# Skip term on ScalarE, the sum of squares by four one-column products, the root ahead of the next row's product

### What is the reference?

```python
xh = xBC[..., :D_INNER].reshape(B, L, NHEADS, HEADDIM)
...
y = _ssd(xh * dt[..., None], dt * A, Bm, Cm)
y = y + xh * D[None, None, :, None]                 # the skip term
y = y.reshape(B, L, D_INNER)
y = y * jax.nn.silu(z)
y = y * jax.lax.rsqrt(jnp.mean(y * y, axis=-1, keepdims=True) + EPS) * norm_w
return jnp.einsum('ble,ed->bld', y, w_out)
```

### Which lines change?

The skip term `xd` is made by four ScalarE copies with a scale per partition, right after the row's `tanh`, and no longer by one GpSimd product. GpSimd's two additions over `gT` go; TensorE sums the four quarters with four products of one column that accumulate in `A[0]`. These products now stand ahead of the wait for the next row's `xdt` and of the product with `w_out`. On GpSimd the power of a row now stands ahead of the next row's `scaled`. Both tables for the loop have new numbers.

```diff
                     pool.tensor_tensor(v3(xdec, NH), v3(xdt, NH), bc(dec_last[:, :].unsqueeze(2), P, NH, HD),
                                        ALU.mult).then_inc(xdec_made.sem, 1)
-                    if r:
-                        pool.wait_ge(*yg_made(blk, r - 1))
-                    pool.tensor_tensor(v3(xd, DI // P), xs[:, 0:DI // P, r * P:(r + 1) * P],
-                                       bc(mam_c[:, C_D:C_D + DI // P].unsqueeze(2), P, DI // P, P),
-                                       ALU.mult).then_inc(xd_made.sem, 1)
-
-                pool.wait_ge(*xs_made(blk, XM - 1))
+
                 scaled(0)
...
                     yield
                     yield
-                    pool.wait_ge(*sq_made(blk, r))
-                    pool.tensor_tensor(v3_(gT[:, 0:2 * P], 2), v3_(gT[:, 0:2 * P], 2), v3_(gT[:, 2 * P:4 * P], 2), ALU.add
-                                       ).then_inc(pool_sq, 1)
-                    pool.wait_ge(pool_sq, blk * B + (r + 1))
-                    pool.tensor_tensor(gT[:, 0:P], gT[:, 0:P], gT[:, P:2 * P], ALU.add).then_inc(sq_sum.sem, 1)
                     if r < B - 1:
-                        scaled(r + 1)
                         yield
                     pool.wait_ge(*var_made(blk, r))
                     pool.tensor_tensor(yst[:, 1:2], yst[:, 0:1], minus_half[:, :], ALU.pow).then_inc(root_made.sem, 1)
+                    if r < B - 1:
+                        scaled(r + 1)
                     yield
...
                     act.wait_ge(*z_raw(blk, r))
                     act.activation(tz[:, :], A[1][:, :], ACT.Tanh).then_inc(z_tanh.sem, 1)
+                    for m in range(DI // P):
+                        last = act.activation(xd[:, m * P:(m + 1) * P], xs[:, m, r * P:(r + 1) * P], ACT.Copy,
+                                              scale=mam_c[:, C_D + m:C_D + m + 1])
+                    last.then_inc(xd_made.sem, 1)
...
                     pe.wait_ge(*yg_made(blk, r))
+                    pe.wait_ge(*sq_made(blk, r))
+                    for m in range(DI // P):
+                        last = pe.matmul(A[0][:, 0:1], gT[:, m * P:(m + 1) * P], ones[:, 0:1], start=(m == 0), stop=(m == 3))
+                    last.then_inc(var_raw.sem, 1)
                     if r < B - 1:
 
                         pe.wait_ge(*xdt_made(blk, r + 1))
                     for m in range(DI // P):
                         pe.matmul(A[2][:, D:2 * D], yg[:, m * P:(m + 1) * P], w_out[:, m, :], start=(m == 0), stop=(m == 3))
-                    pe.wait_ge(*sq_sum(blk, r))
-                    pe.matmul(A[0][:, 0:1], gT[:, 0:P], ones[:, 0:1], start=True, stop=True).then_inc(var_raw.sem, 1)
                     for k in range(KD):
                         last = pe.matmul(A[2][:, k * P:(k + 1) * P], h[:, k, t], ident[:, :], start=True, stop=True)
                     last.then_inc(out0_raw.sem, 1)
...
-AHEAD0 = [3, 6, 7, 0, 3, 3, 0, 1, 0, 3, 10,
-          0, 0, 0, 0,
-          1, 2, 1, 1,
-          0, 0, 1, 4,
-          4, 2, 4]
-AHEAD1 = [1, 8, 5, 4, 2,
+AHEAD0 = [2, 7, 6, 0, 4, 3, 1, 0, 1, 2, 10,
+          0, 0, 0, 1,
+          0, 2, 1, 1,
+          0, 0, 3, 5,
+          3, 0, 4]
+AHEAD1 = [2, 6, 5, 6, 1,
           3, 3, 2, 0, 3, 0, 0,
-          5, 0, 1, 0, 1, 0, 1,
+          4, 1, 1, 0, 1, 0, 1,
           1, 1, 0, 0, 0, 0, 1,
-          3, 4, 3, 3, 0, 1]
+          3, 4, 3, 3, 1, 0]
```

More of the change, by code:

```diff
@@ L272, in program @@
         pool_chain = one("pool_chain")
-        pool_sq = one("pool_sq")
         set_dve = one("set_dve")
@@ L329, in program @@
         sq_made = signal("sq_made", B)
-        sq_sum = signal("sq_sum", B)
         var_raw = signal("var_raw", B)
```

### Where does the old version spend its time?

How to read it: one execution, slowest core, us unless ns; L and a number is a source line. 1 busy time by engine, 2 the same in 40 slices (tenths; PEclk the granted TensorE clock), 3 DMA queues, 4 the chain that set the end, 5 groups by cost and what they waited for, 6 DMA issues and landing times.

```text
span 1958.7 us, 29423 instructions
## 1 busy us (share of the span) xinstructions
PE 1630.5 (83%) x10188; PEld 1169.2 (60%) x10188; DVE 1306.5 (67%) x3448; ACT 735.2 (38%) x1278; POOL 329.9 (17%) x379
## 2 busy tenths in 40 slices
PE   4676966697998889897998889897998889898868
PEld 4463654466665666566665666666665666565646
DVE  4774784368866787668866787658865787645542
ACT  0314411262343624452443624352343624334332
POOL 1131240003300232003400232003300232000000
PEclk8787997699999999998998999989998899998979
DMA  5120100001000110001000110001000110000000
GB/s 221 35 100 11 52 17 1 11 2 52 17 12 13 30 39 12 11 6 49 17 12 13 30 39 12 3 11 52 17 12 13 30 39 1 3 10 1 1 11 12
DMA packets 63790, 50.26 MB, mean 26 GB/s; under 512 B 4098, under 2 KB 62484, under 8 KB 62868
## 3 DMA queue, kind: packets, MB, share of 16 engines
q1 hardware_dynamic: 63636, 48.20, 7.7%
HBM read 42.95 MB, written 5.24 MB: 25 GB/s over the span
## 4 chain that ended last, share of the span: by engine, by line
PE 50%; DVE 28%; issue 10%; ACT 9%; POOL 2%; DMA 0%; DVEq 0%; SPq 0%; ACTq 0%; POOLq 0%
PE F L1562 9%; PE F L1586 8%; PE A L1345 7%; PE F L1345 3%; PE F L1605 3%; DVE area_s L1032 3%; PE A L1431 2%; PE A L1496 2%; DVE xs L1090 2%; PE A L1505 2%; PE A L1487 2%; DVE xd L1011 2%; ACT hT L687 2%; ACT u_ring L818 1%; PE F L1618 1%
## 5 line engine op out<-in xcount | busy, mean ns | idle before, releaser
L1586 PEld LDWEIGHTS F<-ffn_w,u_ring 128*128 128x128 f32 x2688 | 348.1, 200 | 95.7 <-issue 61.9
L1586 PE MATMUL F<-ffn_w,u_ring 128*128 128x128 f32 x2688 | 370.4, 287 | 20.2 <-DVE rt L1187 13.3
L1562 PE MATMUL F<-gl,ffn_w 128*128 128x512 f32 x672 | 347.1, 643 | 33.8 <-ACT u_ring L818 21.0
L818 ACT ACTIVATE u_ring<-F,ffn_c 128x512 f32<-128x512 f32 x336 | 224.6, 689 | 191.3 <-PE F L1562 188.7
L1562 PEld LDWEIGHTS F<-gl,ffn_w 128*128 128x128 f32 x672 | 121.8, 203 | 161.8 <-issue 93.6
L1237 DVE SCALAR_TENSOR_TENSOR fo<-F,gates,fo 128x128 f32<-128x128 f32 x448 | 125.6, 342 | 80.6 <-PE F L1586 77.8
L1345 PE MATMUL A<-hT,w_in 128*128 128x128 f32 (+1 forms) x704 | 159.1, 377 | 0.0
L577 POOL TENSOR_TENSOR area_v<-tails,ones 128x12 f32<-128x12 f32 x48 | 15.0, 312 | 719.0 <-ACT hT L687 709.1
L1345 PEld LDWEIGHTS A<-hT,w_in 128*128 128x128 f32 x704 | 100.6, 203 | 37.3 <-issue 37.2
L643 POOL TENSOR_TENSOR x<-gate_bc,out_bias 128x1024 f32<-128x1024 f32 x24 | 59.2, 2468 | 276.4 <-DVE x L982 227.1
L1345 PE MATMUL A<-lin_w,hT 128*128 128x512 f32 (+1 forms) x256 | 91.0, 498 | 16.6 <-DVE ygq L1162 16.2
(11 more groups left out here) (244 smaller groups left out, 3016.8 us busy)
## 6 DMA issues: line engine op xcount, KB each, us to landing
area_v<-decays SPq DMA_DIRECT2D x24, 512.0 KB, 3.7
eb<-decays SPq DMA_DIRECT2D x64, 128.0 KB, 3.0
ffn_w<-in_ffn_w SPq DMA_DIRECT2D x2, 3208.0 KB, 16.5
x<-in_x SPq DMA_DIRECT2D x8, 512.0 KB, 4.3
ygq<-decays SPq DMA_DIRECT2D x8, 512.0 KB, 4.2
out<-x SPq DMA_DIRECT2D x8, 512.0 KB, 3.1
xs<-in_wmod SPq DMA_DIRECT2D x1, 1536.0 KB, 8.2
ffn_w<-in_wmod SPq DMA_DIRECT2D x1, 1536.0 KB, 15.4
```

The lines of the kernel that those rows point to most:

```text
L818: act.activation(u[j % RING][:, :], F[j % 2][:, :], ACT.Gelu, bias=ffn_c[y][:, col:col + 1]).then_inc(u_made[y].sem, 1)
L1562: pe.matmul(F[j % 2][:, :], w[:, c0:c0 + P], gl[:, :], start=True, stop=True).then_inc(hid_raw[y].sem, 1)
L1586: last = pe.matmul(F[2 + n % 2][:, t], u[j % RING][:, t], w[:, c0:c0 + L], start=(j == js[0]), stop=(j == js[-1] and not shared))
```

### How long did it take before?

| what | value |
|---|---|
| time, median of 3 runs | 1957.52 us (1955.28 to 1958.95) |
| profiled execution: time / span | 1960.38 us / 1958.7 us |
| TensorE matmul busy | 1630.5 us, 83% |
| VectorE busy | 1306.5 us, 67% |
| ScalarE busy | 735.2 us, 38% |
| GpSimd busy | 329.9 us, 17% |
| chain that ended last | PE 50%, DVE 28%, issue 10%, ACT 9%, POOL 2% |
| mean granted TensorE clock | 0.923 of full |

### Faster or slower?

Change in run time: +2.1%.

The changed kernel takes 1998.82 us (median of 4 runs, 1995.98 to 2004.15) against 1958.24 us before (4 runs). The ratio is 1.021, with a 95% interval of 1.0188 to 1.0232: 40.6 us slower.

What follows compares the result with a forecast made beforehand. The prediction saw engines waiting on each other in a ring in the first attention's rows, TensorE nearly full. From 1957.5 us, 28 gained less about 14 given back made 1943 us, 8 times in 10 between 1925 and 1961.

Steps and rivals of the forecast that it cites:

- Nothing for the tables: The new numbers in both interleaving tables were counted at zero in the forecast sum.
- 14 us given back by code: About 14 us of the 28 us gain lost again to TensorE's added work and expert activations that start later.
- A row gains 0.9 us, 28 us at most: First attention's rows: VectorE no longer waits for the root, 0.48 + 0.41 us a row, over 32 rows.
- the one weight load: The one-column product's weight load, about 0.41 us; without it ahead, the identity products were to end that much earlier.
- 39 us of TensorE's work: Four one-column products instead of one: 1.2 us more a row over 32 rows, free where TensorE waits for `xdt`.
- ACT gains 1.1 us a row, mostly into idle time: Four ScalarE pieces of about 0.28 us a row, mostly fitting idle time but able to hold up an expert's activation.
- The way to the slower side: TensorE has no gaps there: 39 us paid, 28 us back, about 1968 us; slower by over 0.2% had chance 0.16.
- the two terms: TensorE's 39 us of added one-column products, against the 28 us gained by taking the root off VectorE's wait.

### Why was the prediction wrong?

The prediction was 1943 us, a gain of 14 us, and 1998.82 us was measured. The main cause is one line of the new table `AHEAD0`, that of a block's third row, which went from `0, 0, 1, 4` to `0, 0, 3, 5`. It puts two more expert slots ahead of the next row's transposes, and the first of them needs a routing row (the router's scores) that VectorE makes only behind its scans. TensorE stopped there 3.59 us instead of 1.62 us in a block of the middle, with the row's own work behind the stop, and ran near half clock behind it; the table orders six of the eight blocks. With that line alone put back the changed kernel took 1954.70 us, 44 us less; with that line alone in the old kernel it took 1988.31 us, 28 us more; and with the line left in place but the routing row made earlier on VectorE it took 1959.83 us.

- **"Nothing for the tables" was the step that failed.** The prediction counted 28 us of gain and 14 us given back by code, and put the tables at zero without a reason, where what each moved slot waits for had to be read. Both new tables on the old code cost 24 us, nearly as much as the whole gain that was counted. The line could be read from the trace: before, TensorE waited 1.62 us for the routing row right behind 2.8 us of transposes and `z` products (943.74 to 946.52). Moving those products behind the wait takes away what filled it and leaves a wait of 4.4 us in all (943.74 to 948.14); with the line alone in the old kernel the stop was 4.28 us. In the changed kernel it was 3.59 us, as VectorE's scans ahead of the routing row were 0.7 us shorter. The other new lines of the tables helped: the changed code took 1966.37 us with both old tables and 1954.70 us with all new lines but this one.
- **Idle time and clock were lost together, in both kernels.** From the second to the fourth row's power of a middle block TensorE was idle 2.83 us at full clock before, 4.60 us at a mean clock of 0.86 after, and 5.50 us at 0.89 in the old kernel with the line alone. As the clock has two levels, 1.2 and 2.4 GHz, this is an estimated 2 × (1 − 0.86) × 32.83 = 9.2 us at the lower one after, worth up to 4.6 us of full-speed work, and 7.1 us, worth up to 3.6, with the line alone. About 6 of the 9 us and half of the 7 lie right behind the stop, the rest at the fourth row's product with `w_out`. With the added idle time, 1.77 and 2.67 us, that covers the 6.25 and 5.87 us by which the stretch grew. With the line put back or the routing row made earlier the stretch ran at 1.00 and took 26.61 and 26.67 us. What the stop would have cost at full clock was not tried; nor is it settled why the line costs 44 us in the new code and 28 in the old, as the stretch grew about as much in both.
- **The clock, and a rule.** In the changed kernel TensorE ran at 0.54 from 962.3 to 969.0 us, right behind the stop, and the same `z` product took 3.62 instead of 1.95 us. The Trainium skill, page "TensorE: Matmul & The Clock Gate", section "HAM oscillation — how this bites in real kernels", says that a long enough wait between groups of products throttles the clock, and that the next group starts slow. The trace agrees at this place. A second stretch at 0.54, from 982.0 us, followed 13 us in which TensorE was busy all the time. The changed code with the old tables, without the long stop, also ran the product with `w_out` at that place in 3.18 us instead of 1.99. Why the clock fell there is not settled.
- **"A row gains 0.9 us, 28 us at most" held in one row of four.** The root did leave VectorE's way: with the changed code on the old tables VectorE waited 2.3 us for it instead of 53.4. But it then waited 65.7 us for the identity products, which stand behind the four one-column products. From the last product that makes `yg` to the scaling by the root it took, in a middle block, 6.97 us instead of 8.40 in the first row, where TensorE had waited for `xdt`; 8.96 instead of 8.74 and 9.28 instead of 9.70 in the next two; and 5.3 to 7.0 us, by the block, instead of 4.71 in the last, which has no next `xdt` to wait for. Over 32 rows that is 258.0 us instead of 259.7: the term was worth about 2 us, not 28. The 0.41 us at which the prediction took the one weight load did not hold anything up: before, the identity products started 0.14 us behind the one-column product (917.19 to 917.33).
- **"39 us of TensorE's work" was too large.** The one-column products took 35.1 us in all against 9.2 us before, 26 us more and not 39: eight passes in a row hold the engine 0.81 us, not 1.6. How much of it was paid in time was not tried alone; the products, their place and the root ahead cost about 0.3% together.
- **"ACT gains 1.1 us a row, mostly into idle time" held.** Four copies took 1.27 us, and the skip term alone on ScalarE left the time at 1.0007 of before. GpSimd lost about half of its work in a row, not most of it: 80 of its 330 us in all.
- **The way to the slower side was named, with the wrong reason.** It was TensorE without gaps, 39 us paid and 28 us back, 1968 us. The changed code with the old tables came near it, 1966.37 us, but by luck: the two terms measured 26 us of busy time and about 2 us of gain. The rest of the loss, about 33 us, had no place in it.

### What carries over to other kernels?

A table that interleaves two stages is a change to the program, and has a price of its own: for each slot that moves, ask what its first instruction waits for, behind what other work the producer makes it, and what filled that wait until now. Where an early slot needs a small result from an engine that works in order, move the producer's instruction first; here three short VectorE instructions ahead of the scans gave back 39 us. Taking a result off the last place of a wait gains only down to the next one to arrive, and what is added ahead of that one can use the gain up: here VectorE waited 58.0 us at that place before, and 68.0 us with the changed code on the old tables.

### What did the runs show of the hardware?

GpSimd's additions had been slowing VectorE's scans, which the prediction did not see. The groups of instructions by line (busy us, mean ns, idle before), before:

```profile
L1032 DVE TENSOR_TENSOR_SCAN area_s<-area_v,ident 128x256 f32<-128x256 f32 x96 | 75.2, 842 | 0.0
```

and after, where GpSimd no longer adds while VectorE scans:

```profile
L1024 DVE TENSOR_TENSOR_SCAN area_s<-area_v,ident 128x256 f32<-128x256 f32 x96 | 58.3, 669 | 0.0
```

With the skip term alone moved, and the additions left on GpSimd, the scans still took 843 ns. In the kernel before itself four scans took 2.43 us in a block's first row, where no addition runs beside them, and 3.13 us in the second, where both do:

```profile
898.91 2.43 DVE L1032 TENSOR_TENSOR_SCAN area_s<-ygq,ident 128x256 f32<-128x256 f32 x4
...
911.31 3.13 DVE L1032 TENSOR_TENSOR_SCAN area_s<-area_v,ident 128x256 f32<-128x256 f32 x4
911.53 0.97 POOL L622 TENSOR_TENSOR ygq<-ygq 128x256 f32<-128x256 f32 x1 [3.92 <-ACT ygq L746]
...
912.59 0.72 POOL L625 TENSOR_TENSOR ygq<-ygq 128x128 f32<-128x128 f32 x1
```

So it is the additions. Without them VectorE had 17 us less to do; what that alone is worth in time was not tried. The Trainium skill, page "SBUF — State Buffer", section "Who interferes with whom", says that a VectorE instruction with two inputs in SBUF contends with a GpSimd instruction that reads SBUF, and the scan has two such inputs; the trace agrees, with 842 against 669 ns.
